# Loading the attention query stack by six transfers of 16 rows in place of three broadcasts

**Profile.** The page is one execution under the profiler, slowest core; times in us unless marked ns, Lnnn a source line. Parts: engine busy times, 40 slices in busy tenths (PEclk is TensorE's granted clock), DMA queues, the critical chain, the costliest instruction groups (busy, mean ns, idle before and its releaser), DMA issues. The chain is left out here.

```text
span 1097.9 us, 20322 instructions
## 1 busy us (share of the span) xinstructions
PE 916.0 (83%) x6970; PEld 471.6 (43%) x6970; DVE 725.6 (66%) x1540; ACT 604.5 (55%) x878; POOL 207.0 (19%) x273
## 2 busy tenths in 40 slices
PE   3259665898989988989899999898755799999996
PEld 3148643443444443534444445332212355554553
DVE  6867676756657665757666677566215788888882
ACT  6835456455545644545445555345404577777775
POOL 0069320000101110110101011101003233434330
PEclk8569976698889999999999999899976899999999
DMA  5192297323333432433443334232315022122121
GB/s 177 57 336 106 58 317 247 126 82 114 89 102 122 127 114 86 133 97 103 123 123 98 115 121 133 72 92 80 115 41 198 21 60 84 57 74 70 57 68 38
DMA packets 76200, 121.61 MB, mean 111 GB/s; under 512 B 8224, under 2 KB 41824, under 8 KB 75104
## 3 DMA queue, kind: packets, MB, share of 16 engines
q1 hardware_dynamic: 69536, 107.70, 30.9%
q10 hardware_dynamic: 6592, 12.98, 3.5%
HBM read 81.79 MB, written 38.54 MB: 110 GB/s over the span
## 5 line engine op out<-in xcount | busy, mean ns | idle before, releaser
L1171 DVE TENSOR_REDUCE attention_mx<-attention_R 128x1 f32<-128x320 f32 x640 | 282.9, 483 | 195.5 <-PE attention_R L727 192.8
L727 PE MATMUL attention_R<-attention_ks,attention_qs 96*128 96x320 bf16 x640 | 158.3, 319 | 53.2 <-DMA attention_qs<-parts_scratch 38.1
L1002 ACT ACTIVATE room<-attention_ST 128x640 f32<-128x640 f32 x160 | 112.5, 704 | 133.4 <-PE attention_ST L747 129.8
L1002 ACT ACTIVATE attention_pr<-attention_ST 128x640 f32<-128x640 f32 x160 | 112.5, 704 | 116.1 <-PE attention_ST L747 114.8
L747 PE MATMUL attention_ST<-attention_qs,attention_ks 98*128 98x320 bf16 (+1 forms) x768 | 147.5, 313 | 0.6 <-ACT room L1002 0.6
L727 PEld LDWEIGHTS attention_R<-attention_ks,attention_qs 96*128 96x128 bf16 x640 | 55.4, 100 | 183.2 <-DVE attention_mx L1171 75.2
L1120 POOL TENSOR_TENSOR attention_qp<-attention_rr,attention_qp 128x320 bf16<-128x320 f32 x40 | 33.0, 825 | 402.2 <-ACT attention_qp L977 402.2
L806 PE MATMUL attention_PJ<-attention_xT,wqT 128*128 128x320 f32 x256 | 98.3, 485 | 6.1 <-DVE attention_rr L1164 4.6
L1429 PE MATMUL ffn_PG<-gT,ffn_xqT 128*128 128x512 bf16 x320 | 85.6, 392 | 2.1 <-issue 1.1
L1186 DVE RECIPROCAL room<-room 128x80 f32<-128x80 f32 x128 | 80.7, 638 | 9.6 <-DMA room<-outs_scratch 9.6
L1429 PE MATMUL ffn_PU<-uT,ffn_xqT 128*128 128x512 bf16 x320 | 84.0, 386 | 0.0
(11 more groups left out here) (222 smaller groups left out, 1483.8 us busy)
## 6 DMA issues: line engine op xcount, KB each, us to landing
outs_scratch<-room SPq DMA_DIRECT2D x32, 320.0 KB, 4.7
parts_scratch<-attention_qp SPq DMA_DIRECT2D x40, 240.0 KB, 4.7
room<-in_L_ffn_w_down_dram SPq DMA_DIRECT2D x8, 1024.0 KB, 6.6
attention_qs<-parts_scratch SPq DMA_DIRECT2D x32, 240.0 KB
attention_qs<-parts_scratch SPq DMA_DIRECT2D x32, 160.0 KB
room<-outs_scratch SPq DMA_DIRECT2D x32, 160.0 KB
attention_aT<-outs_scratch SPq DMA_DIRECT2D x32, 160.0 KB
ffn_ha<-h_scratch SPq DMA_DIRECT2D x20, 256.0 KB, 3.4
```

The source lines that it names most:

```text
L727: mm(R[:, k, 0:SEQ], qsf[p][0:KR, 128 * t:128 * t + 128], ks[par][0:KR, 2 * p + t // 10, :], start=True, stop=True).then_inc(c_m.sem, 1)
L1002: nc.scalar.activation(pr[p % 2][:, unit // 2, 2 * (unit % 2):2 * (unit % 2) + 2, :], ST[n % 2][:, :, 0:SEQ], ACT.Exp).then_inc(c_e.sem, 1)
L1171: nc.vector.reduce_max(mx[p % 2][:, t:t + 1], R[:, t % 2, 0:SEQ], axis=AX.X).then_inc(c_mr.sem, 1)
```

**Old kernel.**

- time, median of 3 runs: 1098.34 us (1096.13 to 1105.04)
- profiled execution: its own time: 1099.69 us
- profiled execution: span: 1097.9 us
- TensorE matmuls busy: 916.0 us (83%)
- VectorE busy: 725.6 us (66%)
- ScalarE busy: 604.5 us (55%)
- hardware DMA queue q1: 69536 packets, 107.70 MB, 30.9% of 16 engines
- mean granted TensorE clock: 0.91

**Task.**

```python
q = (x @ Wq.T).reshape(batch, seq, N_HEADS, HEAD).transpose(0, 2, 1, 3)
k = (x @ Wk.T).reshape(batch, seq, N_KV_HEADS, HEAD).transpose(0, 2, 1, 3)
v = (x @ Wv.T).reshape(batch, seq, N_KV_HEADS, HEAD).transpose(0, 2, 1, 3)
k = jnp.repeat(k, GROUPS, axis=1)
v = jnp.repeat(v, GROUPS, axis=1)
scores = scale * jnp.einsum('bhqd,bhkd->bhqk', q, k)
weights = jax.nn.softmax(scores.astype(jnp.float32), axis=-1)
attn = jnp.einsum('bhqk,bhkd->bhqd', weights, v)
return attn.transpose(0, 2, 1, 3).reshape(batch, seq, HIDDEN) @ Wo.T + bo
```

**Modification.** The count that `rows` waits for goes from 3 to 6 transfers, and `load_queries` issues one transfer for each 16 rows of the stack, from the scratch tensor's part itself, where it issued one broadcast for each part. The same bytes go to the same places.

```diff
-        c_kl, c_ql = C("key_stack_loaded", 48), each("query_stack_loaded", 48)
+        c_kl, c_ql = C("key_stack_loaded", 48), each("query_stack_loaded", 16 * TERMS)
...
                     src = D_["parts"][p + 1].rearrange("s (e h) t -> s e (h t)", e=D)
                     for r0, r1, part in QSTACK:
-                        k = (r1 - r0) // D
-                        sp.dma_start(qsf[p][r0:r1, :], src[part:part + 1].to_broadcast([k, D, GH * SEQ])).then_inc(c_ql[p].sem, 16)
+                        for k in range(r0, r1, D):
+                            sp.dma_start(qsf[p][k:k + D, :], src[part]).then_inc(c_ql[p].sem, 16)
```

**Estimate beforehand.** TensorE was taken to set the pace in the attention stage. Savings of 28.6, perhaps 5 and 8 us, together 42, took 1098 to 1056 us, raised to 1058 for a possible VectorE wait; range 1040 to 1084 us.

**Effect.** Faster: a run takes 3.9% less time than it did.

| | before | after |
|---|---|---|
| median of 3 runs | 1098.34 us (1096.13 to 1105.04) | 1056.66 us (1055.50 to 1057.41) |
| span of the profiled execution | 1097.9 us | 1054.9 us |
| mean granted TensorE clock | 0.910 | 0.926 |

The ratio over all runs is 0.9606, 95% interval 0.954 to 0.9673: 3.9% faster (the two medians alone stand as 0.962). First the page of after: busy times, packets, and the two groups of matmuls that read the query stack (columns as on the page: busy us, mean ns of one, then idle time of the engine before them).

The account below looks back on a forecast made before the run.

Parts of the forecast that it names:

- The ten shorter waits: Attention stage: TensorE's waits for the query stack other than the longest, 28.6 us together, would all go.
- the first wait: Attention stage: TensorE's 9.5 us wait for the query stack, where other loads fill the queues; perhaps 5 us would go.
- The clock: After each stall, about 4 us at granted clock 0.71 and 0.50, worth 1.6 us; half counted over ten, 8 us.
- a wait on VectorE that might surface: Attention stage: allowance for a new wait once the stalls go, moving the forecast from 1056 to 1058 us.
- Six issues: SyncE's stack loads: issue grows from 1.92 to 2.5 us, the last landing about 3.5 us later, before the stall began.
- The way to a slower kernel: SyncE: 0.67 us per 16-row issue, 4.0 us a group, late stores, landings perhaps no shorter: 1115 us; slower by over 1%: 0.04.
- Three, two and one copies: Query stack broadcasts: each transfer is divided along its outermost dimension, keeping three, two and one DMA engines busy.
- The same engine: Query stack broadcasts: one DMA engine gets a copy from each of the three transfers.

**Why the prediction was right.**

The cause of the gain, as the runs show it: each of the two broadcasts that filled most of the query stack (the 96 rows that a group's matmuls read) put its copies on as many DMA engines as it had copies, three and two of sixteen, and both began on the same ones, so 33 of the stack's 96 rows went through each of two engines. Eleven times, four of them in the first 110 us of the attention stage and then once a batch, the stack landed after TensorE had need of it and TensorE, VectorE and ScalarE came to a stop. Three facts show this. The wait of TensorE for the stack fell from 38.1 us to 3.8. With three transfers kept but 48, 32 and 16 plain rows outermost the kernel took 1055.4 us, as fast as with six (1056.7). With six transfers kept but each read as two outermost sets of 8 rows it took 1132.1 us and the wait was 60.6 us. So the gain did not need more transfers, and a stack without any repeated source was slow once it was confined to two engines. That repetition costs nothing at all beside this is not shown.

Point by point:

- The ten shorter waits, 28.6 us, were to go. They went, all ten: the matmuls that read the stack waited for it once in the whole stage afterwards.
- Of the first wait, 9.5 us, perhaps 5 us were to go. 5.7 went: it is 3.8 us now. Other loads, of the feed-forward weights, fill the engines there; from 165 to 170 us the DMA share was 0.99 before and 1.04 after.
- The clock was to give back half of 1.6 us for each of ten stalls, 8 us in all. This term was mis-sized: the same matmuls kept TensorE busy for 903.5 us after 916.0, which is 12.5 us. Before, one stall at 468 to 470 us was followed by two stretches of 2 us at a granted clock of 0.71 and 0.50; without the stall the same place ran at 1.00. The two levels are 1.2 and 2.4 GHz, and 0.71 is a mixture of them. That the 12.5 us belong to the stalls is supported by the seven kernels: the mean time of the 640 matmuls that give the row maxima goes from 311 and 312 ns with 3 to 4 us of waiting through 315 and 316 with 14 to 15 us, and 319 with 38.1, to 321 with 60.6. The size is that of one execution of each kernel; over fourteen other executions of the kernel before, the mean granted clock lay between 0.901 and 0.914, against 0.926 to 0.927 in the three after.
- 2 us were kept back for a wait on VectorE that might surface. 3.6 us did, where the matmuls of the row maxima wait for VectorE's previous one (10.0 to 13.6 us). The sum is 34.3 + 12.5 - 3.6 = 43.2 us, beside 43.0 in the span; forecast was 42 less 2.
- The forecast of 1058 us lies within 2 us of the 1056.7 measured. Some of that closeness is luck: the gain from the clock was put 4.5 us too low and the wait on VectorE 1.6 us too low, which partly cancel, and the kernel before varies by 9 us from run to run.
- Six issues were to take 2.5 us, with the last transfer landing 3.5 us later. They took 2.65 us (mostly 2.65 to 2.73, at times up to 4.7), and the landing 2.7 us. The way to a slower kernel, a 16-row issue that costs 0.67 us like a broadcast, did not come about: it cost 0.44 us. The 0.67 was itself too high: 1.92 us for the three broadcasts are 0.64 each, 3.8 us for six.
- Three, two and one copies were to keep three, two and one engines busy. This step failed for the single copy. By packets under 512 bytes, which rose by 75 a stack load, the single copy already ran on sixteen engines: with one small packet for each engine of a transfer, the six transfers make 96, and 96 less 75 is 21, or 3 + 2 + 16; with 3 + 2 + 1 the rise would have been 90. It cost the forecast nothing, since the two broadcasts alone filled two engines.
- The same engine was to get a copy of each transfer. The halves of the change bear it out for the two broadcasts: with only the broadcast of three copies taken apart the kernel took 1065.1 us, with only that of two 1068.7, and the wait was 14.3 and 14.7 us. If the two had used different engines, each half would have left the other broadcast's 16 rows on one engine and gained little. The Trainium skill (DMA: Bandwidth & Descriptors, Why a DMA increments its semaphore by 16 and not by 1) says that such a transfer uses the lowest-numbered engines, and the equal halves agree.

One reading formed afterwards fell. I had put part of the late landing down to two loads queued ahead of the stack on the same engines. With each of these cut in two, which by the packets halved the engines of each and, if all begin on the same engine, put twice as many rows in all on those that were left, the kernel was slower, 1116.0 us against 1104.3, but the stack landed 10.6 us after its first issue as before. The part of the landing that does not depend on the rows, some 6 us, stays unexplained.

**What to carry to other kernels.**

Look at the outermost length of a transfer, not only at its bytes. Here a broadcast with its three or two copies outermost ran on three or two DMA engines. With 16, 32 or 48 plain rows outermost the same bytes went over all sixteen, and three such transfers were issued faster than the broadcasts (1.27 us against 1.92); one transfer a copy cost a little more issue (2.65 us) and ended the stalls as well. In the profile it showed as a stall on a load while the DMA share stood at about two sixteenths (0.11 to 0.13); the change in small packets counted the engines. The stalls that went also gave back slow clock behind them, here 12.5 us on top of 34.3.

**What the runs showed of the hardware.**

- Small packets counted the engines exactly in these kernels: 8224 before, 10624 after, and 9088, 7936, 9664 and 9184 in the four that changed the stack's loads, the last four worked out beforehand from one small packet per engine and transfer. For the kernel with the loads ahead of the stack cut in four, 8608 was expected and 8224 came, as the engines of those loads had been taken wrongly from their source.
- The more rows on the fullest engine, the later the stack landed: 12.5, 10.6, 8.7 and 8.6 us after its first issue with 48, 33, 20 and 19 rows of 2,560 bytes, in one stall of each kernel. That is 0.13 to 0.15 us a row; by the medians over the stalls (12.6, 11.2, 8.6, 8.6) it is 0.10 to 0.19.
- A transfer on few engines also took longer to issue: 16 rows cost SyncE 0.44 us over sixteen engines (2.65 us for six) and 0.65 us over two (3.87 us for six), with the same bytes. The source over two engines also had one dimension more, and no run took the two apart.
- The stores queued behind the stack (outputs and query parts) landed in 2.5 and 2.3 us once it was spread, after 4.7 and 4.4 before, though their own form did not change.
- The more short stalls a kernel had, the slower its matmuls were on the mean: 640 equal ones took 311 ns each with 3.8 us of stalls, 319 with 38.1 and 321 with 60.6. Behind one stall the granted clock stood at 0.71 and 0.50 for 2 us each.
